# Row scatters and late gathers in other steps of a selective scan, and VectorE's side work behind the next product

### Which function is being tuned?

```python
def _selective_scan(u, delta, A, Bm, Cm, Dv):
    deltaA = jnp.exp(delta[..., None] * A)
    deltaB_u = delta[..., None] * Bm[:, :, None, :] * u[..., None]
    def step(h, t):
        dA_t, dBu_t, C_t = t
        h = dA_t * h + dBu_t
        y = jnp.einsum('bdn,bn->bd', h, C_t)
        return (h, y)
...
h = _L0_tok_ref(x, L0_tok_W)                      # rows of a table of 8000 x 192
h = h + _L0_attn_ref(_layernorm(h), ...)          # in_proj, conv, silu, scan, gate, out_proj
h = h + _L0_ffn_ref(_layernorm(h), ...)           # router, top 2 of 8 experts, silu between two products
```

### Which lines change?

The eight scatters of a chunk move from one a step (steps 0 to 7) to steps 1, 6, 12, 13 and 14, up to two in one step; the last chunk has a table of its own, with three in step 2. The gathers of the last two chunks' rows (eight) move from ahead of the first `hc` into chunk 1, at the scatters' steps, under a semaphore of their own. On VectorE the next `dbu` is made directly behind the scans, and the step's side work follows it; only in step 15 does the product stay behind the side work, since it needs the next chunk's `du`.

```diff
-SCATTERS = {n: n for n in range(2 * TPC)}
+SCATTERS = {1: (0, 1), 6: (2,), 12: (3, 4), 13: (5,), 14: (6, 7)}
+LAST_SCATTERS = {0: (0, 1), 2: (2, 3, 4), 11: (5,), 12: (6,), 13: (7,)}
+GATHERED_LATE = 2 * TPC
...
-        gathered = [sem(f"gathered{k}") for k in range(4)]
+        gathered = [sem(f"gathered{k}") for k in range(5)]
...
+            def gather(g, landed):
+
+                nc.gpsimd.indirect_dma_start(
+                    h_all[:, g, :], None, emb, bass.IndirectOffsetOnAxis(ids_sb[:, g:g + 1].bitcast(U32), 0),
+                    bounds_check=VOCAB - 1, oob_is_err=False).then_inc(landed, 16)
+
             pool.wait_ge(ids_in, 16)
-            for g in range(GT):
+            for g in range(GT - GATHERED_LATE):
...
-                nc.gpsimd.indirect_dma_start(
-                    h_all[:, g, :], None, emb, bass.IndirectOffsetOnAxis(ids_sb[:, g:g + 1].bitcast(U32), 0),
-                    bounds_check=VOCAB - 1, oob_is_err=False).then_inc(gathered[min(g // TPC, 3)], 16)
+                gather(g, gathered[min(g // TPC, 3)])
...
                     if c > 1:
-                        if n in SCATTERS:
-                            scatter(c - 2, SCATTERS[n])
+                        for k in (LAST_SCATTERS if c == NCH - 1 else SCATTERS).get(n, ()):
+                            scatter(c - 2, k)
+                    if c == 1:
+                        for k in SCATTERS.get(n, ()):
+                            gather(GT - GATHERED_LATE + k, gathered[4])
...
                 if c == 3:
-                    act.wait_ge(gathered[3], 16 * (GT - 3 * TPC))
+                    act.wait_ge(gathered[3], 16 * (GT - GATHERED_LATE - 3 * TPC))
+                if c == NCH - 2:
+                    act.wait_ge(gathered[4], 16 * GATHERED_LATE)
...
                     else:
                         for m in range(MT):
                             scan(c, n, m)
+                    if n < N - 1:
+                        spread_b(c, n + 1)
                     if not more and n == 3:
                         first_table()
...
                     if more and n == N - 1:
                         softplus_end(c + 1)
-                    if n + 1 < N or more:
                         spread_b(c, n + 1)
```

### Where does the old version spend its time?

One profiled execution on the slowest core, in us unless ns is written; L12 is line 12 of the kernel. 1 busy time (PEld: TensorE's weight loads), 2 busy tenths in 40 slices (PEclk: granted clock), 3 DMA queues, 4 the chain that ended last, 5 costly groups with the idle time before them and its releaser, 6 DMA issues. The chain is left out here.

```text
span 1158.1 us, 14155 instructions
## 1 busy us (share of the span) xinstructions
PE 1041.4 (90%) x4364; PEld 613.1 (53%) x4364; DVE 831.3 (72%) x997; ACT 686.1 (59%) x1408; POOL 745.0 (64%) x351
## 2 busy tenths in 40 slices
PE   8978899999889889888988986768999999999995
PEld 3333353444435435334443532423788898999895
DVE  7879999999999999999999999999341111111111
ACT  2767669758758767875864873554544444444441
POOL 5876676679769858868976976796334433333333
PEclk9989999999999999999999997888999999999998
DMA  2323632722633453372273345366279887888772
GB/s 56 88 96 90 176 89 93 199 91 90 181 104 112 124 148 116 94 200 83 97 182 102 124 119 153 103 175 173 58 180 205 195 211 186 192 197 209 191 175 23
DMA packets 103755, 158.60 MB, mean 137 GB/s; under 512 B 11922, under 2 KB 83042, under 8 KB 103680
## 3 DMA queue, kind: packets, MB, share of 16 engines
q1 hardware_dynamic: 85680, 127.62, 37.5%
q0 software_dynamic: 18000, 30.08, 14.0%
HBM read 126.06 MB, written 18.21 MB: 125 GB/s over the span
## 5 line engine op out<-in xcount | busy, mean ns | idle before, releaser
L684 POOL TENSOR_TENSOR hc<-hst,c_bc 128x1536 f32<-128x1536 f32 x126 | 433.2, 3438 | 158.7 <-DVE dbu L1692 155.9
L1273 PE MATMUL y_ps<-hc,ident 128*128 128x512 f32 x756 | 386.9, 653 | 87.3 <-POOL hc L684 87.1
L978 ACT ACTIVATE decay_ps<-delta,a_neg 128x512 f32<-128x512 f32 (+1 forms) x384 | 246.4, 679 | 217.1 <-DVE hst L1676 175.4
L1273 PEld LDWEIGHTS y_ps<-hc,ident 128*128 128x128 f32 x756 | 147.2, 205 | 290.0 <-issue 165.1
L1676 DVE TENSOR_TENSOR_SCAN hst<-decay_ps,dbu 128x1024 f32<-128x1024 f32 x115 | 263.4, 2290 | 19.6 <-issue 5.8
L1692 DVE TENSOR_TENSOR dbu<-du,b_bc 128x1536 f32<-128x1536 f32 (+1 forms) x128 | 252.2, 1970 | 1.6 <-DVE du L1545 1.2
L716 POOL DMA_INDIRECT out<-ys,token x72 | 111.9, 1554 | 193.2 <-DMA out<-ys,token 88.6
L1105 ACT ACTIVATE xp<-tr,affine 64x256 f32<-64x256 f32 (+3 forms) x160 | 77.5, 536 | 136.2 <-PE tr L1378 135.6
L1400 PE MATMUL hp<-xp,w_sb 64*128 64x256 f32 (+1 forms) x1440 | 152.6, 363 | 0.0
L1667 DVE TENSOR_TENSOR_SCAN hst<-decay_ps,dbu 128x512 f32<-128x512 f32 x118 | 141.3, 1198 | 0.2 <-DVE dbu L1692 0.2
L1400 PEld LDWEIGHTS hp<-xp,w_sb 64*128 64x128 f32 x1440 | 126.4, 188 | 19.9 <-issue 8.1
(11 more groups left out here) (240 smaller groups left out, 1062.8 us busy)
## 6 DMA issues: line engine op xcount, KB each, us to landing
b_bc<-b_scratch SPq DMA_DIRECT2D x64, 512.0 KB, 4.4
c_bc<-c_scratch SPq DMA_DIRECT2D x64, 512.0 KB, 5.4
w_sb<-w SPq DMA_DIRECT2D x40, 576.0 KB, 5.7
w_sb<-w SPq DMA_DIRECT2D x40, 288.0 KB, 4.1
w_sb<-w SPq DMA_DIRECT2D x40, 192.0 KB, 4.0
xt<-lists SPq DMA_DIRECT2D x32, 197.0 KB, 4.6
delta<-du POOLq DMA_DIRECT2D x7, 768.0 KB, 6.8
delta<-sp_one POOLq DMA_DIRECT2D x7, 768.0 KB, 6.0
```

The source lines that it names most:

```text
L684: nc.gpsimd.tensor_tensor(hc[:, n % HS, :, :], hst[:, n % 2, :, :], c_bc[:, (n // CG) % 2, n % CG:n % CG + 1, :].broadcast_to([P, MT, CH]) ...
L978: nc.scalar.activation(decay_ps[:, m, t:CH], delta[:, s, m, t:CH], ACT.Exp, scale=a_neg[:, m, n:n + 1]).then_inc(decay_ready, 1)
L1273: mm = nc.tensor.matmul(y_ps[:, m, :], ident[:, :], hc[:, n % HS, m, :], start=False, stop=(n == N - 1))
```

### How long did it take before?

| | |
|---|---|
| time, median of 3 | 1160.63 us |
| span of the profiled execution | 1158.1 us |
| VectorE (DVE) busy in the span | 831.3 us, 72% |
| VectorE busy in 331 to 429 us, a stretch of 98 us | 95.8 us |
| GpSimd (POOL) busy in the same stretch | 79.4 us |
| `dbu` products on VectorE | 128, mean 1970 ns, 252.2 us in all |
| `hc` multiplies on GpSimd over three tiles | 126, mean 3438 ns |
| row scatters on GpSimd | 64, mean 1892 ns |

### What happened to the run time?

Change in run time: +2.1%.

The changed kernel takes 1185.49 us (median of 4 runs, 1181.43 to 1187.71) against 1160.65 us for the kernel before in the same runs: a ratio of 1.0213, 95% interval 1.0184 to 1.0241, slower by about 25 us. VectorE is busy for 843.5 us after 831.3, although its largest products have become shorter. The whole loss lies in the scan chunks: their last scan ends at 838.89 us after 813.02, and what follows takes 345.6 us after 345.1.

A forecast was written before the change was run, and what follows sets the result against it. VectorE was taken to bound the seven scan chunks. Chunk 1 +6.3, chunks 2 to 6 +6.5, the last about +2 and gathers -5.7 gave +9 us, some 1169 us; predicted 1168 us, range 1144 to 1190.

The forecast's parts named there:

- two tiny VectorE operations: Top-two search's subtraction and second pick sum wait for hc: about 2.7 and 3.2 us, 5.9 us in each of seven chunks.
- Scatters: Most moved scatters end before the next product: 3.8 us gained a chunk, 1.2 us left for steps 1 and 6.
- shift: Eight-element VectorE shift, first behind the product, starts ahead of hc and wins 0.8 us a chunk.
- gathers: Eight late gathers no longer hold the first hc: 5.7 of the 5.83 us before the third scan go.
- the last chunk: Last scan chunk, with its table beside delayed scatters: about +2 us.
- The faster way: Pick sum keeps VectorE ahead of hc: 22 us fall away, about 1147 us; chance of a faster kernel overall 0.30.
- The surcharge of 18 us: If the small scalar operation behind the shift also waits for hc, another 6 x 3 = 18 us come on top.

### Why the prediction had the side right and the size wrong

The prediction said slower, 1168 us with 1144 to 1190; measured were 1185.49 us, inside that range, but a forecast loss of about 7 us (9 in its own sum) was 25.

**The main cause, predicted and shown: two tiny VectorE operations behind the product wait for GpSimd's `hc`.** Work that stood between the scans and the product now stands behind the product, at the moment when `hc` starts, and the subtraction of the top-two search and the sum of the picks, both with two inputs in SBUF, end when the 3.43 us multiply ends. The prediction put them at 2.7 and 3.2 us each, 41 us in seven chunks; the trace of the changed kernel has 20.3 and 23.4 us for the two groups after 1.3 and 1.5, 40.9 us more. With these two pieces alone back ahead of the product the kernel took 1155.8 us instead of 1185.5; with `hc` cut to 1.81 us the two groups shrank to 7.8 and 12.1 us. The Trainium skill says in "SBUF — State Buffer", section "Who interferes with whom", that a VectorE instruction with two SBUF inputs contends with a GpSimd instruction that reads SBUF, that this contention is an exclusive lock, and that the order of issue decides which of the two blocks. The trace agrees: `hc` starts first, the subtraction 0.68 us behind it, and the subtraction ends at 415.38 us, `hc` at 415.37.

**Scatters, shift and gathers: right, the first a little low; the last chunk: too low.** The prediction gave the moved scatters a gain of 3.8 us a chunk, with 1.2 us left for those that still met a product, and 0.8 us a chunk to the shift. Products fell by 25.1 us, since hardly one is lengthened now (0.1 to 0.7 us a chunk was left), and the shift by 4.9 us. The last chunk, put at about +2 us, took 5.5 us more (106.9 after 101.4): one small operation of its table lasted 4.1 us. The 5.7 us for the gathers came as the 5.8 us of idle time ahead of chunk 0's third scan that vanished.

**The step that failed: the sum held no term for ScalarE.** It took every microsecond won on VectorE as won for the kernel, as if nothing else were near. VectorE's waits for decays rose from 3.3 to 26.2 us, +22.9, which took back nearly all that the scatters gave. Three things make them. Before, steps lengthened by scatters hid ScalarE's side work of step 4; where none was lengthened, the kernel before already waited 1.66 us before step 5. The gate, too, went behind the product, so TensorE got it later: TensorE's waits for the gate, those of its weight loads and of its products added up, came to 41.2 us instead of 11.3 (150 to 750 us). ScalarE then waited for TensorE, and the decays of step 7 came late. And in three of chunks 1 to 6 TensorE's granted clock fell as it waited for the gate: in chunk 1 it was 0.50 of full speed for the 6 us behind, six products took 5.49 us instead of 2.84, and the scan of step 5 waited 4.11 us, while in chunk 3, with the same wait for the gate and the clock at 1.00, it waited 1.65. With the gate alone put back the waits for decays fell to 1.8 us and the kernel took 1175.3 us. That run also lengthened other steps, so the exact share of each is open. A shorter ScalarE alone did not cure it: without the gate's SiLU the waits were still 19.9 us.

**The rivals that I had named.** The faster way, the pick sum keeping ahead of `hc` for an end near 1147 us, did not come: it began 0.15 us behind `hc`'s start and waited 3.32 us. The surcharge of 18 us, for the small scalar operation behind the shift, did not come either: it took 0.16 us, but it started 0.09 us ahead of `hc` (379.34 and 379.43 us), so whether it would wait was not put to the test.

**Taken apart.** With VectorE's new order alone the kernel took 1197.9 us after 1159.8; with the new places of the scatters and gathers alone it took 1151.4. The loss is the order's.

### What carries over to other kernels?

Ask of each instruction that is moved what it will now run beside, not only how long it is: two-input work on VectorE from SBUF belongs where GpSimd rests. Here only operations that followed the product at once, without a wait for a result of their own, started ahead of the `hc` that it releases. When one engine is relieved, look in its unhindered steps for the next engine's wait; here a chunk without scatters already showed 1.66 us before the change. And keep what another engine waits for, like the gate, ahead of work that only seems more urgent: here TensorE's wait for it cost its own length and, in three chunks, a lower granted clock behind it.

### What did the runs show of the hardware that was not expected?

A VectorE operation with one input was caught as well. In the last chunk `taken`, 8 elements a partition, took 4.14 us: it started at 761.75 us, while a scatter was being issued on GpSimd (761.42 to 762.39), and ended at 765.89, where the `hc` that began at 762.41 ended (765.86). Another of its kind, `te_i`, took 0.17 us beside the same scatter. With the new order alone a small scan, both inputs in SBUF, took 3.76 us in its place: it started at 767.09 us, also while a scatter was being issued, and ended at 770.85, the next `hc` at 770.80. Why one waits and another does not was not tried.

The search's `MAX8` instructions (4 in 0.37 us) and the gate, which reads PSUM and SBUF (1.75 us), ran beside `hc` without a delay of note: not all of VectorE's work is held.

Issuing an indirect transfer on GpSimd is drawn out by VectorE's product as well: in the kernel before, a scatter issued at 365.17 us beside a product that ran to 366.63 took 2.33 us, and in the changed kernel one at 383.03 us, beside scans alone, took 0.99 us.
